# Pair statistics a step ahead in a graph network kernel, with GpSimd's additions behind its gathers and the head of VectorE reordered

**Profile.** The page is one execution under the profiler, slowest core; times in us unless marked ns, Lnnn a source line. Parts: engine busy times, 40 slices in busy tenths (PEclk is TensorE's granted clock), DMA queues, the critical chain, the costliest instruction groups (busy, mean ns, idle before and its releaser), DMA issues.

```text
span 1024.3 us, 19955 instructions
## 1 busy us (share of the span) xinstructions
PE 937.8 (92%) x5994; PEld 824.5 (80%) x5994; DVE 776.6 (76%) x2062; ACT 555.0 (54%) x1083; POOL 593.0 (58%) x601
## 2 busy tenths in 40 slices
PE   1769999999999999999999999999999999999997
PEld 1558788788878878878887887888888788888886
DVE  5657778877877887787787788778778877877753
ACT  1235555565565556556555555655655565565554
POOL 7754656655664665666566566556646656665211
PEclk9979999999999999999999999999999999999999
DMA  5233544444453444445445444444544444454342
GB/s 167 75 83 94 154 127 128 126 153 127 125 162 120 132 132 143 128 130 159 125 125 152 128 129 128 152 125 129 161 117 131 134 143 127 130 160 125 87 126 74
DMA packets 114100, 132.51 MB, mean 129 GB/s; under 512 B 17984, under 2 KB 70080, under 8 KB 113984
## 3 DMA queue, kind: packets, MB, share of 16 engines
q1 hardware_dynamic: 101440, 105.43, 33.7%
q0 software_dynamic: 12544, 25.72, 10.1%
HBM read 92.07 MB, written 39.00 MB: 128 GB/s over the span
## 4 chain that ended last, share of the span: by engine, by line
PE 55%; DVE 35%; ACT 6%; issue 3%; DMA 1%; SPq 0%; ACTq 0%; DVEq 0%
PE l_ps L520 18%; PE l_ps L505 13%; DVE shift L746 11%; PE agg_ps L474 9%; DVE st L712 7%; DVE st L717 7%; PE l_ps L510 6%; PE edge_ps L458 4%; PE node_ps L466 4%; ACT hid L616 3%; DVE res L789 3%; DVE lo L773 3%; ACT hi L609 3%; DVE total L727 1%; DVE square L733 1%
## 5 line engine op out<-in xcount | busy, mean ns | idle before, releaser
L381 POOL TENSOR_TENSOR xb<-xin,b2n 128x512 f32<-128x512 f32 x98 | 126.4, 1291 | 295.7 <-DVE res L789 295.7
L365 POOL DMA_INDIRECT gath<-in_x,src_all x196 | 212.8, 1086 | 50.1 <-issue 32.3
L365 POOL DMA_INDIRECT gath<-in_x,dst_all x196 | 186.9, 954 | 61.3 <-issue 61.3
L624 ACT ACTIVATE h<-xin,shift,rs 128x128 f32<-128x128 f32 x392 | 170.2, 487 | 82.6 <-DVE shift L746 82.6
L505 PE MATMUL l_ps<-hi,w1n_hi 128*128 128x512 f32 x392 | 158.7, 405 | 44.5 <-ACT hid L616 44.5
L520 PE MATMUL l_ps<-w2n,hid 128*128 128x128 f32 x1568 | 191.0, 275 | 0.0
L520 PEld LDWEIGHTS l_ps<-w2n,hid 128*128 128x128 f32 x1568 | 183.0, 192 | 0.1
L768 DVE SCALAR_TENSOR_TENSOR lo<-node_ps,hi 128x512 fp32r<-128x512 f32 x98 | 67.7, 691 | 117.8 <-ACT hi L607 117.8
L616 ACT ACTIVATE hid<-l_ps,b1n 128x512 f32<-128x512 f32 x196 | 133.2, 680 | 39.1 <-PE l_ps L510 38.0
L505 PE MATMUL l_ps<-hi,w1n_lo 128*128 128x512 f32 x392 | 153.2, 391 | 0.0
L616 ACT ACTIVATE hid<-l_ps,b1e 128x512 f32<-128x512 f32 x98 | 67.6, 689 | 154.2 <-PE l_ps L510 154.2
(11 more groups left out here) (92 smaller groups left out, 1481.8 us busy)
## 6 DMA issues: line engine op xcount, KB each, us to landing
win<-rel_rows SPq DMA_DIRECT2D x392, 66.0 KB
xin<-in_x_tiles SPq DMA_DIRECT2D x98, 256.0 KB, 4.4
out<-res SPq DMA_DIRECT2D x98, 256.0 KB, 2.3
rel_rows<-rel_row SPq DMA_DIRECT2D x49, 264.0 KB, 2.1
ea_in<-in_ea_t SPq DMA_DIRECT2D x49, 256.0 KB, 3.4
gath<-in_x,src_all POOLq DMA_INDIRECT x196, 3.6
gath<-in_x,dst_all POOLq DMA_INDIRECT x196, 3.2
w1e<-in_L_gnn_re_w SPq DMA_DIRECT2D x1, 384.0 KB
```

Source lines behind the costliest of these rows:

```text
L365: nc.gpsimd.indirect_dma_start(gath[b][:, s, k, :], None, x, bass.IndirectOffsetOnAxis(ap=idx[:, e * T + k:e * T + k + 1], axis=0)).then_i ...
L381: nc.gpsimd.tensor_tensor(xb[r][:, :, :], xin[r][j % 2][:, :, :], b2[1][:, :].unsqueeze(1).to_broadcast([P, T, D]), ALU.add).then_inc(xb_s ...
L624: last = nc.scalar.activation(h[r][:, k, :], xin[r][j % 2][:, k, :], ACT.Identity, bias=shift[:, b:b + 1], scale=rs[:, b:b + 1])
```

**Old kernel.**

| | before |
|---|---|
| time, median of 3 runs | 1025.0 us (1024.7 to 1025.88) |
| profiled execution: its time; its span | 1026.14 us; 1024.3 us |
| TensorE busy | 937.8 us (92%) |
| VectorE busy | 776.6 us (76%) |
| ScalarE busy | 555.0 us (54%) |
| GpSimd busy | 593.0 us (58%) |
| TensorE busy from 0 to 80 us | 44.1 us |
| TensorE busy from 100 to 300 us | 189.24 us |
| granted TensorE clock, mean of the span | 0.992 |

**Computes.**

```python
h = jnp.maximum(_layernorm(x, axis=-1), 0.0)                  # x: 50000 x 128
rel_inputs = jnp.concatenate([h[src], h[dst], edge_attr_128], axis=-1)
rel_effects = relu(rel_inputs @ re_w1 + re_b1) @ re_w2 + re_b2  # 384 -> 256 -> 128
agg_effects = segment_sum(rel_effects, dst, num_segments=50000) # dst is sorted
updated = relu(concat([h, agg_effects]) @ ea_w1 + ea_b1) @ ea_w2 + ea_b2  # 256 -> 256 -> 128
return x + updated
```

**Patch.**

- The statistics of pair j+2, instead of j+1, are made in joint step j, together with those of edge group e+1. The edge steps ahead of the joint ones make those of pairs 0 and 1.
- `rs` and `shift` have two buffers, x has three per r, and x with its bias two per r.
- ScalarE normalises tile 1 of pair j+1 at the start of joint step j, and tile 2 around its second hidden activation; `high_ea` moves from the start of the step to behind the first hidden activation of tile 1.
- GpSimd issues all eight gathers of a step first, and then makes `low_ea` and both `keep_x`. Before, `keep_x` of tile 2 stood among the gathers, and belonged to the step's own pair.
- VectorE makes the mark of tile 2 behind the edge results, no longer beside that of tile 1.
- In the head, VectorE looks for the window starts ahead of the weight split, and prepares edge group 0 ahead of the split of the node weights; the edge steps invert and half normalise ahead of the edge results. ScalarE calls one square root on a constant first. GpSimd sets its constants ahead of its first gather.

The pair steps are changed in the same way and are left out of this diff, as is the renaming of buffers by number at their uses.

```diff
-        rs = sb("rs", [P, ST])
-        shift = sb("shift", [P, ST])
+        rs = [sb(f"rs{b}", [P, ST]) for b in range(2)]
+        shift = [sb(f"shift{b}", [P, ST]) for b in range(2)]
...
-        xin = [None] + [[sb(f"xin{r}{b}", [P, T, D]) for b in range(2)] for r in (1, 2)]
-        xb = [None] + [sb(f"xb{r}", [P, T, D]) for r in (1, 2)]
+        xin = [None] + [[sb(f"xin{r}{b}", [P, T, D]) for b in range(3)] for r in (1, 2)]
+        xb = [None] + [[sb(f"xb{r}{b}", [P, T, D]) for b in range(2)] for r in (1, 2)]
...
+        def pair_of(n):
+            j = n - FIRST + 1
+            return j if 0 <= j < NJ else None
+
         def stats_turn(j, fast):
-            if fast or j == 0:
-                return j + FIRST
-            return EG + j - 1
+            if fast or j < 2:
+                return j + FIRST - 1
+            return EG + j - 2
...
             def load_x(r, j):
-                wait(sp, normed[r], (j - 1) * T)
-                wait(sp, xb_set[r], j - 1)
-                sp.dma_start(xin[r][j % 2][:, :, :], tile_of(x_tiles, tile_no(r, j))).then_inc(x_loaded[r][j % 2], 16)
+                wait(sp, normed[r], (j - 2) * T)
+                wait(sp, xb_set[r], j - 2)
+                sp.dma_start(xin[r][j % 3][:, :, :], tile_of(x_tiles, tile_no(r, j))).then_inc(x_loaded[r][j % 3], 16)
...
-            pool.wait_ge(idx_loaded, 32)
-            gather(0)
-            nc.gpsimd.iota(node_no[:, :], pattern=[[1, G]], base=0, channel_multiplier=0,
-                           allow_small_or_imprecise_dtypes=True).then_inc(consts, 1)
             nc.gpsimd.memset(end_row[:, :], 0.0).then_inc(end_set, 1)
             for b in range(2):
                 nc.gpsimd.memset(rel_row[b][:, :, D:ROW], 0.0).then_inc(end_set, 1)
             pool.wait_ge(end_set, 3)
             nc.gpsimd.memset(end_row[:, D:D + 1], -1.0).then_inc(end_set, 1)
+            nc.gpsimd.iota(node_no[:, :], pattern=[[1, G]], base=0, channel_multiplier=0,
+                           allow_small_or_imprecise_dtypes=True).then_inc(consts, 1)
+            pool.wait_ge(idx_loaded, 32)
+            gather(0)
             gather(1)
...
                 set_dst(e)
+                if e + 2 < EG:
+                    gather(e + 2)
                 if last:
                     pool.wait_ge(loaded[1], LOADS)
                     for r in (1, 2):
                         keep_x(r, 0, fast)
-                if FIRST <= e + 1 < EG:
+                if FIRST < e + 1 < EG:
                     low_ea(e + 1)
...
             def joint_step(e, j):
                 set_dst(e)
                 if e + 2 < EG:
-                    gather(e + 2, range(0, 2))
+                    gather(e + 2)
                 if e + 1 < EG:
                     low_ea(e + 1)
-                if j > 0:
-                    keep_x(2, j, True)
-                if e + 2 < EG:
-                    gather(e + 2, range(2, T))
                 if j + 1 < NJ:
-                    keep_x(1, j + 1, True)
+                    for r in (1, 2):
+                        keep_x(r, j + 1, True)
 
...
+            act.wait_ge(consts, 7)
+            nc.scalar.activation(root[:, :], eps[:, :], ACT.Sqrt)
             high_ea(0, True)
-            act.wait_ge(consts, 7)
-            deviations(0, blocks(0))
+            deviations(0, 0, None)
             high_edges(0)
             act.wait_ge(loaded[0], LOADS)
 
...
                 hidden(0, turn, 0, before_edge(e, fast))
                 hidden(0, turn, 1, before_edge(e, fast))
                 if e + 1 < EG:
-                    deviations(e + 1, slice(0, ST if last else 2 * T))
+                    deviations(e + 1, e + 1, pair_of(e + 1) if e + 1 <= FIRST else None)
                     high_edges(e + 1)
                 if last:
                     normalise(1, 0, True)
...
             def joint_step(e, j):
                 turn = edge_turn(e, True)
                 more = j + 1 < NJ
+                if more:
+                    normalise(1, j + 1, True)
+                hidden(0, turn, 0, before_edge(e, True))
+                if more:
+                    normalise(2, j + 1, True, range(0, 2))
+                deviations(e + 1, some(e + 1, EG), pair_of(e + 1))
+                hidden(0, turn, 1, before_edge(e, True))
+                if more:
+                    normalise(2, j + 1, True, range(2, T))
+                hidden(1, turn + 1, 0, before_node(1, j, True))
                 if e + 1 < EG:
                     high_ea(e + 1, True)
-                hidden(0, turn, 0, before_edge(e, True))
-                if more:
-                    deviations(e + 1, slice(0 if e + 1 < EG else 2 * T, ST))
-                hidden(0, turn, 1, before_edge(e, True))
-                if more:
-                    normalise(1, j + 1, True, range(0, 1))
-                hidden(1, turn + 1, 0, before_node(1, j, True))
-                if more:
-                    normalise(1, j + 1, True, range(1, 3))
                 hidden(1, turn + 1, 1, before_node(1, j, True))
-                if more:
-                    normalise(1, j + 1, True, range(3, T))
                 hidden(2, turn + 2, 0, before_node(2, j, True))
                 hidden(2, turn + 2, 1, before_node(2, j, True))
                 if more:
...
                 if e + 1 < EG:
                     high_edges(e + 1)
                 if more:
-                    normalise(2, j + 1, True)
                     high_nodes(2, j + 1, True)
 
...
             compare_rows()
+            find_starts()
             split_weights(0)
             low_ea(0)
-            find_starts()
             decide()
+            prepare(0, 0, None)
+            normalise_edges(0, range(T))
+            low_edges(0)
             dve.wait_ge(idx_loaded, 32)
             nc.vector.tensor_copy(dst_f[:, :], dst_all[:, :]).then_inc(dst_cast, 1)
             split_weights(1)
-            prepare(0, 0, None)
-            normalise_edges(0, range(T))
-            low_edges(0)
 
             def edge_step(e, last, fast):
                 if e + 1 < EG:
-                    what = (e + 1, e + 1, 0 if last else None)
-                    if e + 1 < FIRST:
+                    what = (e + 1, e + 1, pair_of(e + 1) if e + 1 <= FIRST else None)
+                    if e + 1 <= FIRST:
                         low_ea(e + 1)
-                    statistics(*what)
-                    totals(*what)
-                    squares(*what)
-                    spreads(*what)
+                    prepare(*what)
+                    normalise_edges(e + 1, range(0, 2))
                 edge_results(e, fast)
                 if e + 1 < EG:
-                    invert(*what)
-                    normalise_edges(e + 1, range(T))
+                    normalise_edges(e + 1, range(2, T))
                     low_edges(e + 1)
...
                 more = j + 1 < NJ
-                what = (e + 1, some(e + 1, EG), some(j + 1, NJ))
+                what = (e + 1, some(e + 1, EG), pair_of(e + 1))
                 statistics(*what)
                 totals(*what)
                 squares(*what)
...
                 invert(*what)
                 if e + 1 < EG:
                     normalise_edges(e + 1, range(T))
-                for r in (1, 2):
-                    if more:
-                        mark(r, j + 1)
-                if more:
+                if more:
+                    mark(1, j + 1)
                     low_nodes(1, j + 1)
                 if e + 1 < EG:
                     low_edges(e + 1)
                 edge_results(e, True)
+                if more:
+                    mark(2, j + 1)
                 node_results(1, j, True)
                 if more:
                     low_nodes(2, j + 1)
```

More of the change, by code:

```diff
@@ L38, in gnn_program @@
     LIMIT = G * (FIRST - 1) - G // 2 + P
-    assert RUN * P == EP and NT * G == NP_ROWS and NT == 2 * NJ and NJ == EG
+    assert RUN * P == EP and NT * G == NP_ROWS and NT == 2 * NJ and NJ == EG and FIRST % 2 == 1
     rel_rows = nc.dram_tensor("rel_rows", [EP + P, ROW], F32, kind="Internal").ap()
@@ L61, in gnn_program @@
         eps = sb("eps", [P, 1])
+        root = sb("root", [P, 1])
         node_no = sb("node_no", [P, G])
@@ L166, in gnn_program @@
         win_used = [None] + [sem(f"win_used{r}") for r in (1, 2)]
-        x_loaded = [None] + [[sem(f"x_loaded{r}{b}") for b in range(2)] for r in (1, 2)]
+        x_loaded = [None] + [[sem(f"x_loaded{r}{b}") for b in range(3)] for r in (1, 2)]
         xb_set = [None] + [sem(f"xb_set{r}") for r in (1, 2)]
@@ L218, in picked, with span @@
             return bank[0:NT, (q % 2) * (RUN + 1):(q % 2 + 1) * (RUN + 1)]
+        def span(e, j):
+            return slice(0 if e is not None else 2 * T, ST if j is not None else 2 * T)
         def some(k, count):
@@ L309, in _ @@
             sp.dma_start(rel_rows[EP:EP + P, :], end_row[:, :]).then_inc(end_stored, 16)
-            for r in (1, 2):
-                load_x(r, 1)
+            for j in (1, 2):
```

(75 more changed lines are left out.)

**Outcome.** The kernel now needs 5.3% less time.

| | before | after |
|---|---|---|
| time, median | 1025.44 us (1024.7 to 1026.0, 4 runs) | 971.0 us (968.8 to 973.84, 4 runs) |
| profiled execution: its time; its span | 1026.14 us; 1024.3 us | 969.67 us; 967.9 us |
| start of the first joint step | 77.03 us | 65.67 us |
| start of the last joint step | 966.45 us | 909.59 us |
| from there to the end | 57.85 us | 58.31 us |

The ratio is 0.9471, with a 95% interval of 0.9442 to 0.95. The two profiled spans differ by 56.4 us, the medians by 54.4 us. Of the 56.4 us, 11.4 us lie ahead of the first joint step and 45.5 us in the 45 steps between the first and the last (889.4 against 843.9 us, so 19.76 and 18.75 us a step); 0.5 us is given back at the end.

A forecast was written before the change was run, and what follows sets the result against it. TensorE was taken to bound the joint steps, stopping once in each for ScalarE's hidden activation. From 1025 us, 45 off for the steps, 4 off for the head and 3 added for new small waits gave 979 us, range 969 to 998.

The forecast's parts named there:

- What bounded the step: Joint steps: TensorE bounds them but waits once a step for ScalarE's hidden activation, 43 waits, 44.5 us in all.
- The size of the steps' gain: Joint steps: TensorE's own 18.75 us of a 19.8 us step should remain; 46 steps times about 1.0 us is 45 us.
- New small waits in the steps take some 3 us: Joint steps: new small waits were expected to give back some 3 us of the gain.
- The head: Before the joint steps: an earlier start and reordered edge steps were counted as 4 us gained in all.
- The start: In the head: looking for the rows ahead of the weight split brings the first edges some 4 us sooner.
- give back 1.6 us and gain about as much: Later edge steps: statistics made sooner cost 1.6 us; preparing ahead of the results gains about as much.
- The way to the slower side: Joint steps: additions begin before the mark and hold it; TensorE loses 1.9 us a step, 1062 us; chance of slower 0.08.

**Why the prediction was right in the time and wrong in parts of its sum.**

The forecast was 979 us, with 969 to 998 as the range; 971.0 us was measured, 54 us below before where 46 had been forecast.

**What bounded the step: right.** It said that TensorE bounds the joint steps but stops once in each for ScalarE's hidden activation, as ScalarE waits for VectorE's tiny shift (128x16, the last of the statistics), which GpSimd's additions hold up. Two rows of one step before show the last two links, ScalarE's wait for the shift and that of TensorE's weight load for the hidden activation:

```profile
519.30 0.49 ACT L624 ACTIVATE h<-xin,shift,rs 128x128 f32<-128x128 f32 x1 [1.87 <-DVE shift L746]
...
520.42 0.19 PEld L505 LDWEIGHTS l_ps<-hi,w1n_hi 128*128 128x128 f32 x1 [1.42 <-ACT hid L616]
```

By the matmul rows TensorE's wait was 44.5 us before, and after the change no wait of TensorE is left between 100 and 920 us. The shift fell from 2.4 to 0.18 us. The main cause of the outcome is that this wait is gone: by the step lengths below it was worth 58 us, to which the head added some 10 and from which slower matmuls took 13. It went in both kernels that made one half of the change. With GpSimd's additions put back among the gathers, but the statistics a step ahead, the shift took 2.42 us again and the time was 970.3 us. With the additions moved alone, the shift took 0.17 us and the time was 967.2 us. Each half is enough by itself; what they have in common is that ScalarE no longer has to wait for a held shift ahead of a hidden activation. They also share the later mark of tile 2 (the mark is the one-hot matrix that VectorE makes for the sum of a tile's edges), which was not tried apart; before, the marks started at 521.37 us in this step, after the wait had ended at 520.42 us, so they were not what it waited for.

The Trainium skill, on its page "SBUF — State Buffer", section "Who interferes with whom", states that a VectorE instruction with two SBUF inputs contends with a GpSimd instruction that reads SBUF, that their shared port pair is an exclusive lock, and that the order of issue decides who is blocked. The traces agree on who pays: the shift, issued 0.15 us after an addition, took 2.44 us, and the addition issued during the mark took 1.38 us in place of 1.30, while the mark kept its 0.69 us. The hold lasted through two additions that ran back to back: the shift ended at 519.26 us, the second addition at 519.21 us.

**The size of the steps' gain: right by luck, as two errors cancel.** It took 1.00 us a step from TensorE's row, called 18.75 us TensorE's own work, and came to 45 us; 45.5 us were measured. But TensorE's own step is shorter: in the kernel with the additions moved alone it is 18.47 us with no idle time, so before the change the wait cost 1.3 us a step, 58 us in 45 steps. The row of the matmul showed only 1.00 us, since matmuls start 0.23 us apart while each row is 0.39 us long, so that 0.16 us of the wait is hidden under the row ahead; and the second matmul after the wait started 0.33 us behind the first, another 0.10 us. That makes 1.26 us. The row of the weight load ahead of it showed 1.42 us, somewhat too much. The missing 13 us went into slower matmuls of layer 1, 395 to 397 ns in place of 389 to 392, 42 of them in a step.

**"New small waits in the steps take some 3 us": this step failed.** There are none. What was given back is four times as large and no wait at all: TensorE is busy throughout, at the full granted clock (1.00, which is 2.4 GHz), in a step that is 0.28 us longer than with the additions moved alone. A part of it was shown to come from the placing of tensors. The change adds a tensor of 4 bytes a partition, the output of the first square root, ahead of the operands. Declared in the same place and never used, in the kernel with the additions moved alone, it takes the time from 967.2 to 978.5 us. In the changed kernel, declaring it last brings 971.0 down to 965.9 us, 3.7 us of it in the steps. The other part, some 9 us, isn't explained.

**The head: right in kind at the start, mis-sized in the edge steps.** It counted 4 us; it was 11.4, or 9.9 against a trace of another kernel with the head as before, since such heads differ by 1.5 us. The start gave 4.3 us, as forecast (the first layer of group 0 begins at 22.96 in place of 27.23 us). The term that failed is that the later edge steps "give back 1.6 us and gain about as much": preparing the next group ahead of the results, tried alone, made the edge steps 5.1 us shorter and the time 5.3 us, since VectorE stood still for 2.9 to 4.1 us in each edge step, waiting for layer 2, before it inverted. These waits stand in the timeline of the head before and were not priced. The gain is not one of TensorE's clock: its granted clock up to the first joint step was 0.90 before and 0.83 after. In the changed kernel the starts of layer 1 of the four groups are 4.3, 5.9, 9.0 and 11.4 us sooner.

**The way to the slower side: it did not happen, by about the margin that was given.** It priced a mark held by the three additions at 1062 us, with a margin of a few tenths of a us. The order was as forecast: the mark starts at 504.20 and the first addition at 504.65 us, 0.45 us later. The mark ended 2.9 us ahead of the matmuls that read it, so a delay of up to that costs nothing: with the additions put back it came later, ended 0.7 us ahead of them, and TensorE did not wait. What a mark behind all three additions would cost was not tried. By the rows after, they end at 508.53 us and the mark would end near 509.2 us, 1.4 us after TensorE wants it; that estimate is near the 1.9 us of the prediction.

**What to carry to other kernels.**

A tiny instruction that takes as long as another engine's run of large ones may well be held, not slow; ask who needs its result next, since here cutting that one dependence removed TensorE's wait as well as removing the hold did. Price a wait of TensorE from the starts of its matmuls, or from the step length of a kernel without it, and not from the idle time of the matmul's row alone. Once TensorE is busy throughout, compare the mean time of one matmul of the same form before and after: a new small buffer, declared ahead of the operands, cost a fifth of the steps' gain here. Declared last, it moves no other tensor.

**What the runs showed of the hardware.**

- The place of tensors in SBUF shows in a float32r matmul of 128x512. With its moving operands on multiples of 64 bytes it took 389 to 391 ns; with them, and every tensor declared after them, 32 bytes further on and no instruction changed, it took 394 to 396 ns, and the kernel 11.3 us more. That it is the matmul's own operand that counts, and not another tensor that moved, is the likely reading and was not tried apart. The 128x128 matmuls of the tile sums, whose moving operand (the mark) moved by the same 32 bytes, took 275 ns in both kernels. Those of layer 2 took 275 to 276 ns everywhere, but their moving operand, the weights, did not move.

```profile
L470 PE MATMUL agg_ps<-hot,win 128*128 128x128 f32 x688 | 90.9, 275 | 0.0
```

```profile
L471 PE MATMUL agg_ps<-hot,win 128*128 128x128 f32 x680 | 89.8, 275 | 0.0
```

- On multiples of 64 bytes the 128x512 matmuls took 392 to 397 ns in the changed kernel with the small tensor declared last, so this is not the only thing that matters.
- A held instruction counts as busy in the profile, and GpSimd instructions back to back hold it through both: the shift of 2.44 us beside two additions of 1.30 and 1.29 us took 0.18 us once they ran later.
- GpSimd's additions seem to hold more than instructions with two SBUF tensors, by one row of the kernel with only the edge steps' order changed: four normalises of 128x128 with one tensor input and two per-partition scalars took 3.90 us while two additions ran that took 2.48 us together, and 1.1 us elsewhere.
